# Another order of VectorE's and ScalarE's work in causal attention, with norm statistics and a value chunk moved

### What is the reference?

```python
# x: (16, 512, 128); 16 heads of 64; 8 experts with 512 hidden, top 2
mod = (_silu(c) @ wmod).reshape(16, 6, 1, -1)
sa, ca, ga, sb, cb, gb = (mod[:, i] for i in range(6))   # ga, gb: magnitude at least 0.25
h = _layernorm(x) * (1 + ca) + sa
x = x + ga * attention(h)        # causal, 16 heads, then W_out and b_out
h = _layernorm(x) * (1 + cb) + sb
x = x + gb * moe(h)              # router, top 2 of 8, gelu, weighted sum

# attention:
q, k, v = (einsum('bsd,dhk->bshk', h, W) for W in (W_Q, W_K, W_V))
scores = where(causal_mask, -1e6, einsum('bqhc,bshc->bhqs', q, k) / 8)
z = einsum('bhqs,bshc->bqhc', softmax(scores), v)
out = einsum('bqhc,chd->bqd', z, W_out) + b_out
```

### What does the change do?

DVE masks in the order of the scores and finishes one head's units in turn: (head 0, unit 0), (0, 2), (1, 2), (1, 0), (0, 1), (1, 1), where it went through units 2, 0, 1 with both heads each. It copies transposes 0 ahead of the rest of z, and transposes 2 between the rests of q and k. ACT follows the order of the masks, rounds z after row tile 2 of head 0, and rounds q before head 1's last two exponentials and k behind them. The norm statistics of the next batch move from the end of pair 1 to pair 2, ahead of the gating of the output projection; applying the norm moves from the end of pair 3 to ahead of the inverted sums there. The value chunks were two each in pairs 0, 1 and 3 and one each in 4 and 5; now a batch's first chunk is made in pair 7 of the batch before, and pair 1 makes one.

```diff
--- before.py
+++ after.py
@@ -25,14 +25,21 @@
 HEAD_COLS = 1280
 
 
-V_CHUNKS = [[0, 1], [2, 3], [], [4, 5], [6], [7], [], []]
+V_CHUNKS = [[1, 2], [3], [], [4, 5], [6], [7], [], [8]]
+V_CHUNKS_FIRST = [[0, 1], [2, 3], [], [4, 5], [6], [7], [], [8]]
+
+
+def chunks(p, first, last):
+
+    now = (V_CHUNKS_FIRST if first else V_CHUNKS)[p]
+    return [] if last and p == 7 else now
 
 KEY_AT = {0: 0, 1: 512, 3: 896, 2: 1024}
 
 
 def masked_at(h, u):
 
-    return (2 + h, 4 + 2 * h, h)[u]
+    return (3 * h, 4 + 2 * h, 1 + h)[u]
 
 
 def adaln_moe_kernel(nc, resid, W_Q, W_K, W_V, W_out, b_out, W1, b1, W2, b2, Wr, br, c_in, wmod, out):
@@ -419,7 +426,7 @@
                             pe.wait_ge(p_norm, pair(8, b, p) + 8)
                         if u < 3 and step is not None:
 
-                            pe.wait_ge(s_masked, pair(8, *step) + 2 + u)
+                            pe.wait_ge(s_masked, pair(8, *step) + (3, 1, 4)[u])
                         if u == 3 and not begin:
                             pe.wait_ge(z_done, pair(1, b, p))
                         if u == 4:
@@ -433,7 +440,7 @@
 
                         if step is not None:
 
-                            pe.wait_ge(s_masked, pair(8, *step) + 1)
+                            pe.wait_ge(s_masked, pair(8, *step) + 2)
                         pe.wait_ge(t_dve, pair(3, b, p) + 3)
                         pe.wait_ge(t_act, pair(2, b, p) + 2)
                         pe.wait_ge(v_done, 8 * b + 4 + 4 * (p // 4))
@@ -445,10 +452,11 @@
                                                probs_T[:, h, KEY_AT[c]:KEY_AT[c] + n], start=(c == 0), stop=(c == NT - 1))
                         mm.then_inc(z_ps, 1)
 
-                    def values(b, p, n):
-
-                        i = V_CHUNKS[p][n]
-                        t, half = i % 4, i // 4
+                    def values(b, p, n, i):
+
+                        t, half = i % 4, (i // 4) % 2
+                        if i == 8:
+                            pe.wait_ge(h_rest, b + 2)
 
                         pe.wait_ge(s_masked, pair(8, b, p) + 8)
                         toks, cols = slice(t * P, (t + 1) * P), slice(half * 512, half * 512 + 512)
@@ -485,8 +493,10 @@
                             prev, prev2, nxt = before(b, p), two_before(b, p), after(b, p)
                             scores(b, p, 0, begin, young)
                             scores(b, p, 2, begin, young)
-                            if p > 0 and V_CHUNKS[p - 1]:
-                                pe.wait_ge(v_done, 8 * b + V_CHUNKS[p - 1][-1] + 1)
+                            ready = chunks(p - 1, first, False) if p > 0 else ([] if first else [0])
+                            if ready:
+                                pe.wait_ge(v_done, 8 * b + ready[-1] + 1)
+                            now = chunks(p, first, last)
                             if p == 6 and not last:
                                 pe.wait_ge(h_full, b + 2)
                             if p == 5 and not first:
@@ -510,16 +520,16 @@
                             if not begin:
                                 transposes(*prev, 1, young, (b, p))
                                 transposes(*prev, 2, young, (b, p))
-                            if V_CHUNKS[p]:
-                                values(b, p, 0)
+                            if now:
+                                values(b, p, 0, now[0])
                             if p == 5 and not last:
 
                                 pe.wait_ge(s_masked, pair(8, b, p) + 8)
                                 h_transposes(b + 1)
                             if not begin:
                                 transposes(*prev, 3, young, (b, p))
-                            if len(V_CHUNKS[p]) > 1:
-                                values(b, p, 1)
+                            if len(now) > 1:
+                                values(b, p, 1, now[1])
                             if not begin:
                                 transposes(*prev, 4, young, (b, p))
 
@@ -560,8 +570,10 @@
                             act.wait_ge(z_ps, pair(1, b, p))
                         act.activation(probs_T[:, u // 2, 512:1024], T_BANK[u], ACT.Copy).then_inc(t_act, 1)
 
-                    def exponentials(b, p, h, u):
+                    def exponentials(b, p, h, u, rows=None):
                         for i, r in enumerate(UNITS[u]):
+                            if rows is not None and r not in rows:
+                                continue
                             at, n, col = ROW_AT[r], (r + 1) * P, 4 * h + r
                             act.wait_ge(s_masked, pair(8, b, p) + masked_at(h, u) + i + 1)
                             part = probs[:, p % 2, h, at:at + n]
@@ -579,11 +591,10 @@
                         act.wait_ge(z_ps, pair(1, b, p) + 1)
                         act.activation(z_hi[:, p, :], z_bank, ACT.Copy).then_inc(z_rounded, 1)
 
-                    def values_out(b, p, n):
-                        i = V_CHUNKS[p][n]
+                    def values_out(b, n, i):
+                        cols = slice((i // 4) % 2 * 512, (i // 4) % 2 * 512 + 512)
                         act.wait_ge(v_ps, 8 * b + i + 1)
-                        act.activation(v_sb[:, i % 4, (i // 4) * 512:(i // 4) * 512 + 512], s_banks[2 + n], ACT.Copy)\
-                            .then_inc(v_done, 1)
+                        act.activation(v_sb[:, i % 4, cols], s_banks[2 + n], ACT.Copy).then_inc(v_done, 1)
 
                     h_evac(0)
                     round_h(0)
@@ -595,32 +606,38 @@
                             begin = first and p == 0
                             has_next = not (last and p == NP - 1)
                             prev, nxt = before(b, p), after(b, p)
-                            for u in (2, 0):
-                                for h in range(2):
-                                    exponentials(b, p, h, u)
-                            exponentials(b, p, 0, 1)
+                            now = chunks(p, first, last)
+                            exponentials(b, p, 0, 0)
+                            exponentials(b, p, 0, 2)
+                            exponentials(b, p, 1, 2)
+                            exponentials(b, p, 1, 0)
+                            exponentials(b, p, 0, 1, [2])
                             if not (first and p < 2) and (p != 2 or first):
                                 round_z(*two_before(b, p))
-                            exponentials(b, p, 1, 1)
+                            exponentials(b, p, 0, 1, [0])
                             if p == 2 and not first:
 
+                                exponentials(b, p, 1, 1)
                                 act.wait_ge(o_ps, b)
                                 round_z(*two_before(b, p))
                             if has_next:
                                 round_q(*nxt, not begin)
+                            if p != 2 or first:
+                                exponentials(b, p, 1, 1)
+                            if has_next:
                                 round_k(*nxt)
                             if not begin:
                                 evac_T(*prev, 1, first and p == 1)
-                            if V_CHUNKS[p]:
-                                values_out(b, p, 0)
+                            if now:
+                                values_out(b, 0, now[0])
                             if p == 5 and not last:
                                 h_evac(b + 1)
                             if p == 6 and not last:
                                 round_h(b + 1)
                             if not begin:
                                 evac_T(*prev, 3, False)
-                            if len(V_CHUNKS[p]) > 1:
-                                values_out(b, p, 1)
+                            if len(now) > 1:
+                                values_out(b, 1, now[1])
 
                     batches(act, body)
                     round_z(B - 1, NP - 2)
@@ -676,21 +693,17 @@
                             dst, src = probs_T[:, :, 1024:1280], bank.rearrange("p (h n) -> p h n", h=2)
                         dve.tensor_copy(dst, src).then_inc(t_dve, 1)
 
-                    def mask_and_max(b, p, u, early):
-                        if u == 2 and not early:
-
-                            wait_alone(dve, t_ps, pair(5, b, p) - 5)
+                    def mask_and_max(b, p, h, u):
                         wait_alone(dve, s_ps, pair(3, b, p) + (1, 3, 2)[u])
-                        for h in range(2):
-                            for r in UNITS[u]:
-                                at, n, col = ROW_AT[r], (r + 1) * P, ROW_IN_BANK[r]
-
-                                dve.tensor_tensor_reduce(out=probs[:, p % 2, h, at:at + n],
-                                                         in0=S_BANK[u][h][:, col:col + n],
-                                                         in1=mask_w[:, 512 - n:512], scale=-SCALE, scalar=BIG,
```

(40 more changed lines are left out.)

### What did one profiled run look like?

The page is one execution under the profiler, slowest core; times in us unless marked ns, Lnnn a source line. Parts: engine busy times, 40 slices in busy tenths (PEclk is TensorE's granted clock), DMA queues, the critical chain, the costliest instruction groups (busy, mean ns, idle before and its releaser), DMA issues. The chain is left out here.

```text
span 2160.0 us, 46057 instructions
## 1 busy us (share of the span) xinstructions
PE 2014.5 (93%) x12751; PEld 1556.0 (72%) x12751; DVE 1688.0 (78%) x4517; ACT 1521.7 (70%) x3749; POOL 722.1 (33%) x1215
## 2 busy tenths in 40 slices
PE   4899998998999999989989999789999999999998
PEld 3676766766767666767667667568888888888887
DVE  5777767777777777777777786589898888898887
ACT  4777767767677677777676777577767777767775
POOL 2344334334443443443334433312222222222222
PEclk9999999999999999999999999999999999999999
DMA  3000000000000000000000000122111112111111
GB/s 106 20 1 1 0 1 1 0 1 1 0 1 0 1 1 0 1 1 0 1 1 0 1 0 1 53 76 69 49 49 44 44 49 73 49 49 44 44 50 44
DMA packets 41996, 49.99 MB, mean 23 GB/s; under 512 B 3176, under 2 KB 23712, under 8 KB 41888
## 3 DMA queue, kind: packets, MB, share of 16 engines
q1 hardware_dynamic: 41632, 48.41, 7.2%
q0 software_dynamic: 256, 0.53, 0.2%
HBM read 44.47 MB, written 4.46 MB: 23 GB/s over the span
## 5 line engine op out<-in xcount | busy, mean ns | idle before, releaser
L340 POOL TENSOR_SCALAR probs<-probs,rdenom 128x512 f32<-128x512 f32 (+3 forms) x1024 | 522.3, 532 | 814.4 <-DVE rdenom L697 814.4
L568 ACT ACTIVATE probs<-probs,neg_max 128x256 f32<-128x256 f32 (+3 forms) x1024 | 561.3, 550 | 298.7 <-DVE neg_max L688 298.7
L688 DVE CUSTOM_DVE_ANT_0 probs<-banks,mask_w 128x256 f32<-128x256 f32 (+3 forms) x1024 | 431.0, 486 | 101.8 <-PE banks L403 97.8
L1006 ACT ACTIVATE hidden<-banks,b_cols 128x512 f32<-128x512 f32 x512 | 348.4, 685 | 198.6 <-PE banks L872 172.9
L1125 DVE TENSOR_TENSOR hid_lo<-hidden,hid_hi 128x512 fp32r<-128x512 f32 x512 | 386.6, 763 | 67.7 <-ACT hid_hi L1014 55.3
L429 PE MATMUL banks<-ident,probs 128*128 128x128 f32 x2560 | 348.6, 275 | 1.2 <-DVE z_lo L701 0.8
L444 PE MATMUL banks<-probs_T,v_sb 128*64 128x512 f32 (+3 forms) x2048 | 307.4, 442 | 33.9 <-DVE neg_max L688 30.6
L429 PEld LDWEIGHTS banks<-ident,probs 128*128 128x128 f32 x2560 | 293.4, 141 | 53.3 <-DVE neg_max L688 11.7
L944 POOL TENSOR_TENSOR acc<-acc,y_w 128x512 f32<-128x512 f32 x112 | 155.2, 1386 | 489.5 <-DVE y_w L1138 489.5
L444 PEld LDWEIGHTS banks<-probs_T,v_sb 128*64 128x64 f32 x2048 | 140.1, 137 | 183.8 <-issue 134.8
L677 DVE COPY probs_T<-banks 128x512 f32<-128x512 f32 x384 | 259.2, 675 | 15.3 <-PE banks L429 15.3
(11 more groups left out here) (138 smaller groups left out, 3493.0 us busy)
## 6 DMA issues: line engine op xcount, KB each, us to landing
w_rows<-w_kept SPq DMA_DIRECT2D x128, 256.0 KB, 3.9
x_all<-in_L_attn_resid_dram SPq DMA_DIRECT2D x16, 256.0 KB, 2.8
out_dram<-y_result SPq DMA_DIRECT2D x16, 256.0 KB, 2.3
w_raw<-in_L_ffn_W_dram SPq DMA_DIRECT2D x12, 256.0 KB, 4.1
hidden<-in_L_ffn_W_dram SPq DMA_DIRECT2D x4, 256.0 KB, 6.4
v_sb<-in_L_attn_W_Q_dram SPq DMA_DIRECT2D x1, 512.0 KB, 6.6
v_sb<-in_L_attn_W_K_dram SPq DMA_DIRECT2D x1, 512.0 KB, 8.3
v_sb<-in_L_attn_W_V_dram SPq DMA_DIRECT2D x1, 512.0 KB, 11.3
```

The source lines that it names most:

```text
L340: pool.tensor_scalar(part, part, rdenom[:, p % 2, 4 * h + r:4 * h + r + 1], 1.0, ALU.mult, ALU.mult)\
L568: act.activation(part, part, ACT.Exp, bias=neg_max[:, p % 2, col:col + 1], scale=-1.0, accum_out=denom[:, p % 2, col:col + 1]).then_inc(p_ ...
L688: dve.tensor_tensor_reduce(out=probs[:, p % 2, h, at:at + n], in0=S_BANK[u][h][:, col:col + n], in1=mask_w[:, 512 - n:512], scale=-SCALE, ...
L1006: act.activation(hidden[:, e % 2, c, :], banks[:, c, :], ACT.Gelu, bias=b1_cols[:, e * HC + c:e * HC + c + 1]).then_inc(hid, 1)
```

### How fast was the old version?

| | |
|---|---|
| median of 3 runs | 2156.57 us (2150.7 to 2157.93) |
| profiled execution | 2161.79 us, span 2160.0 us, granted clock 0.994 |
| PE busy | 2014.5 us (93%) |
| PE weight loads | 1556.0 us (72%) |
| DVE busy | 1688.0 us (78%) |
| ACT busy | 1521.7 us (70%) |
| POOL busy | 722.1 us (33%) |

### Did it help?

Run time went down by 1.7%.

The changed kernel takes 2116.83 us (median of 4 runs, 2116.69 to 2117.44) against 2155.82 us of the kernel before in the same comparison: ratio 0.9828, 95% interval 0.9815 to 0.9841. (The profile of the kernel before comes from an execution of 2161.8 us, 6 us above that median.) That is 39.0 us less, inside the range of 2070 to 2128 us; 63 us less was forecast.

A forecast was written before the change was run, and what follows sets the result against it. TensorE nearly the limit in attention, the rest a loop between engines; 2.1 + 0.7 + 0.4 + 0.8 = 4.0 us per batch, 64 us for 16 batches, gives 2093; predicted 2094 us, 2070 to 2128 in 8 of 10 cases.

The forecast's parts named there:

- TensorE as the limit, and VectorE's loop behind it: Attention stage: TensorE busy 76.14 of 82 us per batch, so about 5.9 us winnable; VectorE's loop sets pairs 6 and 7.
- The 2.1 us in pairs 6 and 7: Pairs without values or norm transposes: mask to mask from 9.91 and 10.15 us to about 8.9 and 9.0, per batch.
- The value chunk, 0.7 us: Pair 1 of the attention loop: one value chunk less, made in pair 7 instead, gives 0.7 us per batch.
- Applying the norm, 0.4 us: Norm's 2.16 us, now ahead of reciprocal and last copy, delays next scores 0.9 us instead of about 1.3: 0.4 per batch.
- Statistics under the projection and small gaps, 0.8 us: Norm statistics placed under the output projection, and small gaps elsewhere in the batch, give 0.8 us per batch.
- The way to the other side: Before next scores: copy of transposes 2, then k's rest in series, adds 0.3 us per pair: 2195 us; slower 0.06.

### Why was the prediction right in its sign and range, and too large in its gain?

**The main cause.** Most of the gain comes from the norm's new places together with the new order of work within a pair: with the order already new, moving the norm statistics and the applying of the norm took 34.8 us off. Another 11.5 us is an accident of where VectorE's loop lies in code memory. Four effects make up the 39 us, read from a chain of kernels that differ by one thing each. Code placement: the kernel before with its VectorE loop 36 instructions later in the program and nothing else changed took 2144.9 us, 11.5 us less than the kernel before beside it (2156.4 us). The new order alone, without the code fetches too and with norm and value chunk where they were, took 2160.8 us: 15.8 us worse. With the norm moved as well 2126.0 us: 34.8 us better, the largest part. With the value chunk moved too 2116.8 us: 9.2 us better. The steps come from three comparisons, in which the kernel before took 2155.8 to 2157.2 us, so each is open by about 1 us, and their sum is 39.6. With its VectorE loop moved 48 instructions further and nothing else changed, the changed kernel took 2161.5 us and was not faster at all. What was not run: the parts of the new order one by one (masks, copies, ScalarE's work), and the norm and value moves in the old order without the code fetches.

**That the time fell inside the range owes something to luck.** Against the kernel before without the code fetches, 2144.9 us, the change is worth 28.1 us, less than half of the 63 forecast.

**TensorE as the limit, and VectorE's loop behind it: right.** TensorE's time without work fell from 5.9 to 3.1 us in 82, and VectorE's stops of 6.6 us before the rests of z went, as forecast. (ScalarE rounded z behind six exponentials, not five as the prediction says; behind five it rounds it now.)

**The 2.1 us in pairs 6 and 7: far less, and the figures that it started from were misread.** The prediction took the 9.91 and 10.15 us from first mask to first mask and expected 8.9 and 9.0. They took 9.31 and 9.66, 1.09 us less, but from first score to first score the two pairs went from 9.40 and 10.04 to 9.26 and 9.68 us, 0.50 us. The rest is how long the first mask comes after the first score: the 10.15 us of pair 7 ended at the late first mask of the next pair 0, and that mask waited for code. In the old order without the fetches pair 7 took 9.36 us from mask to mask on average, in the changed kernel 9.61, with a value chunk more. The room was there all the same: TensorE was idle for 1.50 us in pair 7 before and for 0.54 now. Two things were left out of the loop. The weighing of values waits for a second mask in the new order; in pair 6 it starts 2.29 us after the first score instead of 2.11. And the rest of k, now last of the chain, is what the second of TensorE's five waits ahead of the first score waits for, with three more behind it. With that wait moved to the end alone, the first score came 0.15 us after k's rest instead of 0.43, pair 6 took 8.99 instead of 9.26 us, and the kernel 2108.2 us.

**The value chunk, 0.7 us: nearly right,** 0.59 us in pair 1 (9.94 to 9.35), and pair 7 took the chunk at no cost (9.66 to 9.68). In the old order, with the code still fetched, the same move gained nothing (2159.3 us): pair 0 grew by what pairs 1, 2 and 4 lost.

**Applying the norm, 0.4 us: far too small with the new order; pair 4 lost 1.72 us, and TensorE's idle time in it fell from 1.72 to 0.05 us.** The prediction took the norm's 2.16 us over to the new place and had it hold up the next scores by 0.9 us. In the new place it takes 1.11 us. Mean ns of one such instruction over the whole run (the number behind the busy time), first in the kernel before, then in the changed one:

```profile
L648 DVE TENSOR_SCALAR xn<-x_all,meanvar,rstd 128x128 f32 (+1 forms) x64 | 33.4, 586 | 1.5 <-POOL rstd L326 1.5
```

```profile
L665 DVE TENSOR_SCALAR xn<-x_all,meanvar,rstd 128x128 f32 (+1 forms) x64 | 17.8, 342 | 1.5 <-POOL rstd L333 1.5
```

Before, these ran after the inverted sums, while GpSimd normalized; now they run ahead of them, while GpSimd waits. The Trainium skill, "SBUF — State Buffer", section "Who interferes with whom", says that a VectorE instruction in a two-port mode, which a tensor_scalar can enter, and GpSimd exclude each other; by that rule the trace agrees, with 2.16 us beside GpSimd's work and 1.11 us without. The price is not fixed: with only the value chunk moved the four took 1.59 us beside GpSimd in most batches. Nor did the last copy behind the norm (of transposes 4) hold up the first mask. In the changed kernel it ends 0.80 us after the first score of pair 4, and the scores of 256 columns, which need the bank that it frees, follow at once; VectorE masks the 512 columns first (copy, then TensorE):

```profile
885.88 0.63 DVE L694 COPY probs_T<-banks 128x512 f32<-128x512 f32 x1
```

```profile
885.71 0.50 PE L410 MATMUL banks<-k_hi,q_hi 64*128 64x512 f32 x2
...
886.57 0.39 PE L410 MATMUL banks<-k_hi,q_hi 64*128 64x256 f32 x2
```

With the norm moves in the old order the copy ended 1.50 us after the first score, the 256 columns were the unit masked first, the first mask came 2.34 us after the first score, and the kernel took 2148.6 us, 9 us less than before. In the new order the first mask came after 1.12 us, and the moves gave 34.8 us. That is the link between the two parts as the timelines show it; no run changed the order of the masks alone.

**Statistics under the projection and small gaps, 0.8 us: wrong as summed up.** Pair 2 grew by 0.35 us, pairs 3 and 5 by 0.15 and 0.20. That is the new order's price: with the order alone pairs 3 and 5 had grown by 0.15 and 0.20 too, and pair 2 by 1.21, to 15.84 us. Moving the norm then gave back 0.84 us in pair 2; in the old order the same move gave 0.23 (14.63 to 14.40).

**The code placement: not foreseen.** The kernel before moves 88 packets of instructions in its run, the changed one 25. A fetch of VectorE's loop in every batch made the first mask of pair 0 come 2.37 us on average after its first score; without it, in the same order, 1.47 us, and pair 0 took 9.68 us instead of 10.71. That is more than all of pair 0's 0.79 us: in the new order without fetches it takes 9.92. The Trainium skill, "Runtime: NRT & Kernel Launch", section "Instruction fetch mechanics", says that a taken branch to code outside what the engine holds forces a fetch before it goes on; with the late mask at the loop's turn in all runs with 88 or 89 packets and in none with 24 or 25, the trace agrees.

**The way to the other side: partly there.** The prediction feared 0.3 us more per pair, as the copy of transposes 2 and then k's rest would stand in series, with k rounded behind two more exponentials. Copy and rest in series did show, as TensorE's 1.8 us of waits for k's rest per batch, but ahead of two pairs, not all eight. K's rounding stands behind the same eight exponentials in both kernels; it is q's that now comes two earlier. What could really have taken the gain was the code fetch, which brought the changed kernel to 2161.5 us: the late first mask, and behind TensorE's idle time of 2.34 us its lower clock, with 16 matmuls in 3.96 us instead of 2.37.

### What carries over to other kernels?

Take a change apart before its parts are called useless: here the norm moves gave 9 us in the old order and 35 us in the new, where the first mask no longer waits for the last copy. Among several waits ahead of one instruction, put the one released last at the end. For a kernel with long loops compare the instruction packets first: a loop that is fetched anew can give or take as much as the change itself (11.5 us and 44.7 us here), and a few idle instructions in the set-up show it. Where a length is read from one engine's instructions, look whether the next one was late for a reason of its own.

### What did the runs show of the hardware beyond that?

- Code placement alone moved the changed kernel by 44.7 us (2116.8 to 2161.5 us) and the kernel before by 11.5 us. Padding VectorE's program alone switches the fetches off and on, so they are VectorE's. Its loop runs 340 instructions per batch before and 362 after, and is fetched in one place and not in another. What decides between the places is open.
- The stall is not of one size: the first mask of pair 0 came 0.90 us later than without a fetch in the kernel before, and 2.0 us later in the changed kernel moved by 48. The clock made the longer stall dearer: of the 3.19 us that pair 0 grew by, 2.09 remain in the one batch at full clock (12.01 against 9.92 us); in twelve of the 14 middle batches the work behind the stall ran in part at 1.2 GHz. The idle time of TensorE alone does not tell which: it idled 2.34 us in one of the twelve, and 2.46 us in the one that kept the full clock. In the kernel before, where it mostly idled 0.9 us there, the clock fell in one pair 0, behind 1.83 us of idle time.
- The order of waits ahead of one TensorE instruction counts: 0.28 us per start (0.43 to 0.15 us).
